# First attention of a two-layer kernel: one more of the four value slots goes from VectorE to ScalarE and GpSimd

## The chip, the cores and the metric

One NeuronCore of a Trainium2 chip runs the whole program. The metric is the device time of one execution in microseconds (us); lower is better. TensorE is called PE in the rows, VectorE DVE, ScalarE ACT, GpSimd POOL.

## The reference

The input is 16 x 512 tokens of 128 numbers. Two layers follow one another, each an attention and a feed-forward part, each with a residual sum and a layer norm. Only the first attention is touched here. It attends, within each token alone, over the H = 4 heads of that token:

```python
q, k, v = (x @ W + b).reshape(b, s, 4, 128)           # for Wq, Wk, Wv
scores  = einsum('bshd,bsgd->bshg', ...) / sqrt(128)  # 4 x 4 per token, with the phases' cosines
attn    = softmax(scores, axis=-1)
out     = einsum('bshg,bsgd->bshd', attn, v)
out     = swapaxes(out, 1, 2).reshape(b, s, 512)
x       = layernorm(x + out @ Wo + bo)
```

The reshape after the swap of axes means that row r of head h's output takes four consecutive tokens, j = 0 to 3, side by side. A mixture of experts, a 16-head attention with rotary positions and a feed-forward part in 4-bit quantization come after it.

## The kernel before

The kernel folds Wv and Wo: for each slot j of the four consecutive tokens TensorE computes z[j] (128 x 512) from the tokens, three groups of 128 columns (g = 1, 2, 3) as differences to g = 0. The attention's result for head h is then a base, plus the sum over the slots j and over g of prob[j, h, g] times the group g of z[j]. The base is the sum of the four slots' g = 0 and stands in the last 128 columns of z[3].

The work is cut into 16 batches of 512 tokens (NB = 16). Each engine runs its own loop `step(b)` over them, in a written order, joined by semaphores only:

- TensorE (L360): `project(b+2)` (eight projections to q and k, three fp16 passes each, two PSUM buffers), `reduce_scores(b+1)` (L320, 32 matmuls that sum the products into scores, first the pair of heads 0 and 1, then 2 and 3), `turn_scores(b+1)` (L329, four transposes) and `values(b+1)` (L344 to L357, the four slots, slot 3 first because it carries the base).
- ScalarE (L404): `exps(b)` (L392), `copy_qk(b+2)` (L382, eight copies of the projections), `scale_last(b)` (L401), `copy_scores(b+1)` (L388). `scale_last` writes for slot 3 the twelve products prob x z, the pieces (three g by four h), to `a_piece` in SBUF.
- VectorE (L470): `softmax(b)` (L432 to L443), with `add_base(b)` (L451, waits for slot 3's values) and the first product q x k of the next batch between its steps; the three other products (L423); then `mix(b, j)` for slots 0, 1 and 2 (L461), twelve multiply-adds each on x_tok, and `add_last(b)` (L468), which adds the summed pieces.
- GpSimd (L487): two additions (L489, L492) that sum the three g of the pieces, 128 x 512 each.

The order of ScalarE's instructions is fixed: the copy of the scores stands behind the pieces, and TensorE's transposes (L329) wait for that copy. The semaphore `piece_done` counts pieces, `piece_sum` the additions, `mix_done` the additions to x_tok.

Of the kernel before, what the change touches and what calls it, by code (L numbers as in the profile page):

```python
# [17 lines left out]
ALU = mybir.AluOpType  # L18
ACT = mybir.ActivationFunctionType
AX = mybir.AxisListType  # L20

P = 128
D = 128
# [128 lines left out]
def attention0_phase(nc, io, per):  # L152
# [16 lines left out]
    with ExitStack() as ctx:  # L169
# [116 lines left out]
        sT = al.sb("a0_sT", [P, S])  # L286
        prob = al.sb("a0_prob", [P, H, H, H])
        row_max, row_sum = al.sb("a0_row_max", [P, H, H]), al.sb("a0_row_sum", [P, H, H])
        piece = al.sb("a0_piece", [P, H - 1, H, D])
        proj = [al.ps(f"a0_proj{i}", [P, S]) for i in range(2)]  # L290
        s_ps = al.ps("a0_s_ps", [P, S])
        st_ps = al.ps("a0_st_ps", [P, H, P])
# [3 lines left out]
        (prod_done, chain, soft, mix_done) = al.sems("a0_dve", "prod chain soft mix")  # L296
        (piece_sum,) = al.sems("a0_pool", "sum")
        block = ctx.enter_context(nc.Block())
        ON_DVE = range(0, H - 1)
        LAST = H - 1  # L300
        PER_J = (H - 1) * H
        MIXES = len(ON_DVE) * PER_J + 2

        @block.tensor
        def _(pe):
            def project(b):
                for n in range(2 * H):
                    wait(pe, qk_done, 2 * H * b + n - 1)
                    w, x = slice(n * D, (n + 1) * D), bass.ds(b * S, S)
                    three_passes(pe, proj[n % 2][:, :], wqk_hi[:, w], wqk_lo[:, w], xT_hi[:, x], xT_lo[:, x]  # L310
                                 ).then_inc(proj_mm, 1)

            def reduce_scores(b):

                wait(pe, sT_done, b)
                for pair in range(0, H, 2):
                    pe.wait_ge(prod_done, H * b + pair + 2)
                    for g in range(H):
                        for h in (pair, pair + 1):
                            mm = pe.matmul(s_ps[h * LANE:(h + 1) * LANE, :], cosw[:, h * H + g, :], prod[:, h, g, :],  # L320
                                           start=(g == 0), stop=(g == H - 1))
                            if g == H - 1:
                                mm.then_inc(s_mm, 1)

            def turn_scores(b):
                pe.wait_ge(sT_done, b + 1)
                wait(pe, soft, 2 * b - 1)
                for j in range(H):
                    mm = pe.transpose(st_ps[:, j, :], sT[:, :].rearrange("p (r j) -> p j r", j=H)[:, j, :], ident[:, :])  # L329
                mm.then_inc(st_mm, 1)  # L330

            def values(b):
                for n, j in enumerate((LAST, *ON_DVE)):
                    if j == LAST:
                        wait(pe, piece_done, PER_J * b)
                        wait(pe, mix_done, MIXES * (b - 1) + 1)
                    else:
                        wait(pe, mix_done, MIXES * (b - 1) + 1 + (j + 1) * PER_J)

                    def tokens(xT, j):  # L340
                        return xT[:, bass.ds(b * S, S)].rearrange("p (r j) -> p j r", j=H)[:, j, :]

                    out = z[j][:, 0:HD - D]
                    pe.matmul(out, tokens(xT_hi, j), wz_hi[:, j, MIXED], start=True, stop=False)  # L344
                    pe.matmul(out, tokens(xT_hi, j), wz_lo[:, j, MIXED], start=False, stop=False)
                    pe.matmul(out, tokens(xT_lo, j), wz_hi[:, j, MIXED], start=False, stop=False)
                    pe.matmul(out, ones_row[:, :], bz_hi[:, j, MIXED], start=False, stop=False)
                    mm = pe.matmul(out, ones_row[:, :], bz_lo[:, j, MIXED], start=False, stop=True)
                    if j == LAST:

                        base = z[j][:, HD - D:HD]
                        for i in range(H):
                            pe.matmul(base, tokens(xT_hi, i), wz_hi[:, i, 0:D], start=(i == 0), stop=False)
                            pe.matmul(base, tokens(xT_hi, i), wz_lo[:, i, 0:D], start=False, stop=False)
                            pe.matmul(base, tokens(xT_lo, i), wz_hi[:, i, 0:D], start=False, stop=False)
                            pe.matmul(base, ones_row[:, :], bz_hi[:, i, 0:D], start=False, stop=False)
                            mm = pe.matmul(base, ones_row[:, :], bz_lo[:, i, 0:D], start=False, stop=(i == H - 1))  # L357
                    mm.then_inc(z_mm, 1)

            def step(b, r):  # L360
                if has(b, 2, NB):
                    project(b + 2)
                if has(b, 1, NB):
                    reduce_scores(b + 1)
                    turn_scores(b + 1)
                    values(b + 1)

            project(0)
            project(1)
            reduce_scores(0)  # L370
            turn_scores(0)
            values(0)
            group_pairs(pe, NB, step)

        @block.scalar
        def _(act):
            def copy_qk(b, r):
                for n in range(2 * H):
                    act.wait_ge(proj_mm, 2 * H * b + n + 1)
                    if n == 0:  # L380
                        wait(act, prod_done, H * (b - 1))
                    act.activation(qkT[:, r, n, :], proj[n % 2][:, :], ACT.Identity, bias=bqk[:, n:n + 1]  # L382
                                   ).then_inc(qk_done, 1)

            def copy_scores(b):
                act.wait_ge(s_mm, H * (b + 1))
                wait(act, st_mm, b)
                act.activation(sT[:, :], s_ps[:, :], ACT.Copy).then_inc(sT_done, 1)  # L388

            def exps(b):  # L390
                act.wait_ge(soft, 2 * b + 1)
                act.activation(prob[:, :, :, :], prob[:, :, :, :], ACT.Exp).then_inc(exp_done, 1)  # L392

            def scale_last(b):

                act.wait_ge(soft, 2 * b + 2)
                act.wait_ge(z_mm, H * b + 1)
                wait(act, mix_done, MIXES * b)
                for g in range(1, H):
                    for h in range(H):  # L400
                        act.activation(piece[:, g - 1, h, :], z[LAST][:, (g - 1) * D:g * D], ACT.Copy,  # L401
                                       scale=prob[:, LAST, h, g:g + 1]).then_inc(piece_done, 1)

            def step(b, r):  # L404
                exps(b)
                if has(b, 2, NB):
                    copy_qk(b + 2, r)
                scale_last(b)
                if has(b, 1, NB):
                    copy_scores(b + 1)  # L410

            copy_qk(0, 0)
            copy_qk(1, 1)
            copy_scores(0)
            group_pairs(act, NB, step)

        @block.vector
        def _(dve):
# [7 lines left out]
            def softmax(b, meanwhile):  # L426
                over_g = [P, H, H, H]
                dve.wait_ge(st_mm, b + 1)
                wait(dve, mix_done, MIXES * b)
                wait(dve, piece_done, PER_J * b)  # L430
                s = st_ps[:, :, :].rearrange("p j (h s) -> p j h s", s=LANE)[:, :, :, 0:H]
                dve.tensor_reduce(row_max[:, :, :], s, AX.X, ALU.max).then_inc(chain, 1)  # L432
                dve.wait_ge(chain, 3 * b + 1)
# [18 lines left out]
                                         ALU.mult, ALU.add).then_inc(mix_done, 1)  # L452

            def mix(b, j):
                dve.wait_ge(z_mm, H * b + j + 2)
                for g in range(1, H):
                    for h in range(H):
                        k = j * PER_J + (g - 1) * H + h
                        dve.wait_ge(mix_done, MIXES * b + max(1, k - H + 2))
                        x = x_tok[:, b * QT + h, :]  # L460
                        dve.scalar_tensor_tensor(x, z[j][:, (g - 1) * D:g * D], prob[:, j, h, g:g + 1], x,  # L461
                                                 ALU.mult, ALU.add).then_inc(mix_done, 1)

            def add_last(b):
                dve.wait_ge(piece_sum, 2 * b + 2)
                dve.wait_ge(mix_done, MIXES * (b + 1) - 1)
                x = x_tok[:, bass.ds(b * QT, QT), :]
                dve.tensor_tensor(x, x, piece[:, 0, :, :], ALU.add).then_inc(mix_done, 1)  # L468

            def step(b, r):  # L470
                if has(b, 1, NB):
# [13 lines left out]
        @block.gpsimd  # L485
        def _(pool):
            def step(b, r):  # L487
                pool.wait_ge(piece_done, PER_J * b + 2 * H)
                pool.tensor_tensor(piece[:, 0, :, :], piece[:, 0, :, :], piece[:, 1, :, :], ALU.add).then_inc(piece_sum, 1)  # L489
                pool.wait_ge(piece_done, PER_J * (b + 1))  # L490
                pool.wait_ge(piece_sum, 2 * b + 1)
                pool.tensor_tensor(piece[:, 0, :, :], piece[:, 0, :, :], piece[:, 2, :, :], ALU.add).then_inc(piece_sum, 1)  # L492
            group_pairs(pool, NB, step)


# [1552 lines left out]
```

## Time and profile before

| | us |
|---|---|
| median of 3 runs | 3135.12 (3133.54 to 3135.82) |
| the profiled execution, its own time | 3134.22 |
| its span in the profile | 3132.5 |
| busy: PE / DVE / ACT / POOL | 2665.1 / 2105.7 / 1926.9 / 2026.0 |
| mean granted TensorE clock, share of full speed | 0.917 |

The first attention's batches lie between about 95 and 436 us of the span; the rest of the program is not changed. All times in the rows are from the start of the span, on the only core. A group of instructions has its busy time and the mean length of one; consecutive instructions overlap, so that the distance from one start to the next is less than the mean length.

### The profile page before, as it was taken

What the parts mean: (1) busy time and instruction counts of PE and PEld (TensorE: products, weight loads), DVE (VectorE), ACT (ScalarE), POOL (GpSimd) and SP (SyncE); (2) the same over time, 40 slices, a digit from 0 to 9 for tenths busy, and PEclk for the clock granted to TensorE, in tenths of its full rate; (3) what the DMA queues carried; (4) which work ended last, traced back from release to release, by engine and by line L of the source; (5) the groups of instructions that cost most, each with busy time, mean ns of one, the idle gap of its engine ahead of it and who ended that gap; (6) DMA issues with size and microseconds to landing.
All of it is one profiled execution on the core that took longest, in us unless ns stands there. A gap on an engine that the chain in (4) does not pass through costs nothing.

```text
span 3132.5 us, 62719 instructions
## 1 busy us (share of the span) xinstructions
PE 2665.1 (85%) x19037; PEld 1492.5 (48%) x19037; DVE 2105.7 (67%) x5348; ACT 1926.9 (62%) x4505; POOL 2026.0 (65%) x2001
## 2 busy tenths in 40 slices
PE   1999944007999289999999999999999999999984
PEld 1333312006999145555555555555555555555542
DVE  5799997003444566777777777777777777777762
ACT  1444412005666477777777777777777777777751
POOL 0011110774555588888888888888888888888741
PEclk8899965558999699999999999999999999999995
DMA  4000006111222222222222222122222222222210
GB/s 122 1 1 0 0 21 234 49 50 59 63 66 63 70 55 65 65 56 65 59 60 67 59 65 65 52 65 65 57 70 60 57 65 59 60 67 56 58 35 7
DMA packets 163937, 181.24 MB, mean 58 GB/s; under 512 B 38128, under 2 KB 101552, under 8 KB 162352
## 3 DMA queue, kind: packets, MB, share of 16 engines
q1 hardware_dynamic: 135856, 151.22, 16.8%
q0 software_dynamic: 8192, 16.79, 2.0%
q10 hardware_dynamic: 19584, 9.44, 1.0%
q8 instruction: 157, 2.57, 0.3%
q14 instruction: 148, 1.21, 0.1%
HBM read 74.04 MB, written 36.18 MB: 35 GB/s over the span
## 4 chain that ended last, share of the span: by engine, by line
PE 62%; issue 1%; DVE 1%; POOL 1%; ACT 1%; DMA 0%; SPq 0%; ACTq 0%; POOLq 0%; DVEq 0%
PE a_turned L1337 17%; PE a_mixed L1349 16%; PE a_score L1327 12%; PE a_work L1299 4%; PE a_work L93 3%; PE a_work L95 3%; PE a_work L94 3%; PE tl_side L1371 2%; PE tl_side L1402 1%; PE tl_side L1408 1%; PE tl_side L1364 1%; PE tl_side L1393 0%; PE tl_side L1382 0%; ACT a_prob L1477 0%; POOL tl_root L1905 0%
## 5 line engine op out<-in xcount | busy, mean ns | idle before, releaser
L1600 DVE CUSTOM_DVE_ANT_0 a_score<-a_score,a_bias 128x512 f32<-128x512 f32 x1024 | 689.0, 714 | 346.7 <-PE a_score L1327 346.7
L1477 ACT ACTIVATE a_prob<-a_score,a_neg_max 128x512 f32<-128x512 f32 x1024 | 692.3, 685 | 41.0 <-DVE a_neg_max L1600 38.7
L1337 PE MATMUL a_turned<-ident,a_prob 128*128 128x128 f32 x4096 | 560.3, 280 | 0.0
L1349 PE MATMUL a_mixed<-a_pT,a_v 128*64 128x512 f32 x2048 | 552.1, 618 | 1.5 <-DVE a_attT L1626 1.5
L1337 PEld LDWEIGHTS a_turned<-ident,a_prob 128*128 128x128 f32 x4096 | 439.3, 141 | 218.3 <-issue 196.7
L1486 ACT ACTIVATE a_pT<-a_turned 128x512 f32<-128x512 f32 x512 | 305.8, 597 | 367.6 <-PE a_turned L1337 364.6
L1872 POOL TENSOR_TENSOR a_qk_lo<-a_qk,a_qk_hi 128x512 f16<-128x512 f32 x256 | 297.2, 1161 | 178.9 <-ACT a_qk_hi L1493 178.3
L1863 POOL TENSOR_TENSOR a_qk<-a_qk,a_cc 128x512 f32<-128x512 f32 x256 | 327.0, 1277 | 48.8 <-DMA a_qk_sw<-a_qk 48.5
L1610 DVE COPY a_pT<-a_turned 128x512 f32<-128x512 f32 x512 | 350.9, 685 | 1.3 <-PE a_turned L1337 1.3
L1866 POOL TENSOR_TENSOR a_qk<-a_qk,a_qk_sw 128x512 f32<-128x512 f32 x256 | 325.7, 1272 | 20.1
L1864 POOL TENSOR_TENSOR a_qk_sw<-a_qk_sw,a_ss 128x512 f32<-128x512 f32 x256 | 326.8, 1277 | 0.0
L489 POOL TENSOR_TENSOR a_piece<-a_piece 128x512 f32<-128x512 f32 x16 | 25.7, 1609 | 379.1 <-ACT a_piece L401 379.1
L856 POOL TENSOR_TENSOR moe_h_lo<-moe_h,moe_h_hi 128x512 f16<-128x512 f32 x144 | 163.5, 1156 | 152.3 <-ACT moe_h_hi L932 152.3
L1327 PEld LDWEIGHTS a_score<-a_qk_hi 64*128 64x128 f16 x1024 | 49.3, 93 | 426.1 <-ACT a_prob L1477 313.6
L960 DVE TENSOR_TENSOR moe_rT_lo<-moe_rT_ps,moe_rT_hi 128x256 f16<-128x256 f32 x72 | 30.6, 424 | 302.3 <-ACT moe_rT_hi L919 302.3
L1327 PE MATMUL a_score<-a_qk_hi 64*128 64x512 f16 x1024 | 200.5, 388 | 11.9 <-POOL a_qk_lo L1872 8.1
L1477 ACT ACTIVATION_READ_ACCUMULATOR a_prob<-a_score,a_neg_max 128x1 f32 x1024 | 209.1, 204 | 0.0
L1327 PE MATMUL a_score<-a_qk_hi,a_qk_lo 64*128 64x512 f16 x1024 | 195.2, 378 | 0.0
L1327 PE MATMUL a_score<-a_qk_lo,a_qk_hi 64*128 64x512 f16 x1024 | 195.1, 378 | 0.0
L809 POOL DMA_INDIRECT moe_rows<-x_tok,moe_dest x128 | 122.8, 960 | 102.9 <-issue 102.9
L867 PE MATMUL moe_rT_ps<-ident,moe_in 128*128 128x128 f32 x144 | 29.5, 287 | 187.6 <-DMA moe_in<-moe_rows 187.6
L1349 PEld LDWEIGHTS a_mixed<-a_pT,a_v 128*64 128x64 f32 x2048 | 101.7, 135 | 149.4 <-issue 105.2
(308 smaller groups left out, 6178.9 us busy)
## 6 DMA issues: line engine op xcount, KB each, us to landing
a_qk_sw<-a_qk SPq DMA_DIRECT2D x1024, 64.0 KB, 2.2
a_rden_bc<-a_rden_rows SPq DMA_DIRECT2D x256, 128.0 KB, 2.9
moe_rows<-moe_zero SPq DMA_DIRECT2D x9, 1024.0 KB, 12.2
moe_in<-moe_rows SPq DMA_DIRECT2D x72, 128.0 KB, 2.1
moe_results<-moe_res ACTq DMA_DIRECT2D x72, 128.0 KB, 2.0
a_rden_rows<-a_rden_T SPq DMA_DIRECT2D x512, 1.0 KB
ld_stage<-in_xT_dram SPq DMA_DIRECT2D x16, 256.0 KB, 2.8
x_rows<-x_tok SPq DMA_DIRECT2D x16, 256.0 KB, 2.3
```

What stands on the lines that cost most here:

```text
L856: pool.tensor_tensor(h_lo[:, r, 2 * hf:2 * hf + 2, :], h32[:, hf, :].rearrange("p (c s) -> p c s", c=2), h_hi[:, r, 2 * hf:2 * hf + 2, :], ...
L1327: mm = pe.matmul(score[(2 * n + h) % 3][:, :], wq[rows, r, 0, q], xk[rows, r, 1, :], start=(a == 0), stop=(a == 2))
L1337: mm = pe.transpose(turned[h][:, c, :], prob[:, p % 2, h, c * P:(c + 1) * P], ident[:, :])
L1349: mm = pe.matmul(mixed[d, :], v32[:, c, d], pT[:, r, h, c, :], start=(c == 0), stop=(c == QT - 1))
L1477: act.activation(prob[:, p % 2, h, :], score[(2 * n + h) % 3][:, :], ACT.Exp, bias=neg_max[:, p, h:h + 1], scale=-1.0, accum_out=sums[:, g ...
L1486: act.activation(pT[:, g % 2, 0, :, p * P:(p + 1) * P], turned[0][:, :, :], ACT.Copy).then_inc(pT0_done, 1)
L1600: dve.tensor_tensor_reduce(out=bank[:, :], in0=bank[:, :], in1=bias[:, 2 * g + h, j:j + S], scale=-UNSCALE, scalar=BIG, op0=ALU.add, op1=A ...
L1610: dve.tensor_copy(pT[:, g % 2, 1, :, p * P:(p + 1) * P], turned[1][:, :, :]).then_inc(pT1_done, 1)
L1863: pool.tensor_tensor(a, a, cc[:, :], ALU.mult).then_inc(rope_step, 1)
L1864: pool.tensor_tensor(y, y, ss[:, :], ALU.mult).then_inc(rope_step, 1)
L1866: pool.tensor_tensor(a, a, y, ALU.add).then_inc(rope_step, 1)
L1872: pool.tensor_tensor(qk_lo[:, r, m, :], qk32[:, r, m, :], qk_hi[:, r, m, :], ALU.subtract).then_inc(rope_lo_done, 1)
```

## The change

`ON_DVE` shrinks from slots 0, 1, 2 to slots 0, 1. Slot 2 (`NEXT`) is now treated as slot 3 (`LAST`): ScalarE writes twelve pieces for it, behind slot 3's. GpSimd sums six groups of pieces with five additions, one after the other. VectorE loses twelve of its 36 multiply-adds for each batch and adds the sum as before. TensorE computes the values in the order 3, 2, 0, 1. The buffer `a_piece` is twice as large.

```diff
-        piece = al.sb("a0_piece", [P, H - 1, H, D])
+        piece = al.sb("a0_piece", [P, 2, H - 1, H, D])
...
-        ON_DVE = range(0, H - 1)
+        ON_DVE = range(0, H - 2)
         LAST = H - 1
+        NEXT = H - 2
         PER_J = (H - 1) * H
         MIXES = len(ON_DVE) * PER_J + 2
+        SUMS = 2 * (H - 1) - 1
...
-                for n, j in enumerate((LAST, *ON_DVE)):
+                for n, j in enumerate((LAST, NEXT, *ON_DVE)):
                     if j == LAST:
-                        wait(pe, piece_done, PER_J * b)
+                        wait(pe, piece_done, 2 * PER_J * b - PER_J)
                         wait(pe, mix_done, MIXES * (b - 1) + 1)
+                    elif j == NEXT:
+                        wait(pe, piece_done, 2 * PER_J * b)
...
             def scale_last(b):
                 act.wait_ge(soft, 2 * b + 2)
-                act.wait_ge(z_mm, H * b + 1)
                 wait(act, mix_done, MIXES * b)
-                for g in range(1, H):
-                    for h in range(H):
-                        act.activation(piece[:, g - 1, h, :], z[LAST][:, (g - 1) * D:g * D], ACT.Copy,
-                                       scale=prob[:, LAST, h, g:g + 1]).then_inc(piece_done, 1)
+                for n, j in enumerate((LAST, NEXT)):
+                    act.wait_ge(z_mm, H * b + n + 1)
+                    for g in range(1, H):
+                        for h in range(H):
+                            act.activation(piece[:, n, g - 1, h, :], z[j][:, (g - 1) * D:g * D], ACT.Copy,
+                                           scale=prob[:, j, h, g:g + 1]).then_inc(piece_done, 1)
...
             def add_last(b):
-                dve.wait_ge(piece_sum, 2 * b + 2)
+                dve.wait_ge(piece_sum, SUMS * (b + 1))
...
-                pool.wait_ge(piece_done, PER_J * b + 2 * H)
-                pool.tensor_tensor(piece[:, 0, :, :], piece[:, 0, :, :], piece[:, 1, :, :], ALU.add).then_inc(piece_sum, 1)
-                pool.wait_ge(piece_done, PER_J * (b + 1))
-                pool.wait_ge(piece_sum, 2 * b + 1)
-                pool.tensor_tensor(piece[:, 0, :, :], piece[:, 0, :, :], piece[:, 2, :, :], ALU.add).then_inc(piece_sum, 1)
+                total = piece[:, 0, 0, :, :]
+                for n in range(1, SUMS + 1):
+                    pool.wait_ge(piece_done, 2 * PER_J * b + (n + 1) * H)
+                    if n > 1:
+                        pool.wait_ge(piece_sum, SUMS * b + n - 1)
+                    pool.tensor_tensor(total, total, piece[:, n // (H - 1), n % (H - 1), :, :], ALU.add).then_inc(piece_sum, 1)
```

## Rows read from the trace of the kernel before

**Rows 1.** Busy time by stretch: length, PE, PEld, DVE, ACT, POOL, clock, DMA.
```profile
350.00:400.00 50.00, 46.95 (x248) 16.63 (x244) 49.41 (x128) 19.23 (x46) 8.07 (x6) 1.00 0.00 1
```
**Rows 2.** Groups from 90 to 440 us: busy, mean ns; idle before, releaser.
```profile
L401 ACT ACTIVATE a_piece<-a_z,a_prob 128x128 f32<-128x128 f32 x192 | 51.1, 405 | 4.2 <-DVE a_prob L443 4.2
...
L320 PEld LDWEIGHTS a_s_ps<-a_prod,a_cosw 128*32 128x32 f32 x512 | 26.1, 111 | 76.4 <-issue 67.6 <-DVE a_prod L423 8.6
...
L329 PE MATMUL a_st_ps<-ident,a_sT 128*128 128x128 f32 x64 | 12.0, 310 | 12.4 <-ACT a_sT L388 12.4
```
**Rows 3.** Timeline of ACT: start, length, idle before with its releaser.
```profile
104.29 0.60 ACT L388 ACTIVATE a_sT<-a_s_ps 128x512 f32<-128x512 f32 x1 [6.28 <-PE a_s_ps L320]
...
123.34 0.60 ACT L388 ACTIVATE a_sT<-a_s_ps 128x512 f32<-128x512 f32 x1 [1.56 <-PE a_s_ps L320]
...
140.47 3.19 ACT L401 ACTIVATE a_piece<-a_z,a_prob 128x128 f32<-128x128 f32 x12
...
206.72 0.60 ACT L388 ACTIVATE a_sT<-a_s_ps 128x512 f32<-128x512 f32 x1 [3.29 <-PE a_s_ps L320]
...
221.07 3.19 ACT L401 ACTIVATE a_piece<-a_z,a_prob 128x128 f32<-128x128 f32 x12
227.73 0.60 ACT L388 ACTIVATE a_sT<-a_s_ps 128x512 f32<-128x512 f32 x1 [3.47 <-PE a_s_ps L320]
...
246.26 3.20 ACT L401 ACTIVATE a_piece<-a_z,a_prob 128x128 f32<-128x128 f32 x12
251.02 0.60 ACT L388 ACTIVATE a_sT<-a_s_ps 128x512 f32<-128x512 f32 x1 [1.56 <-PE a_s_ps L320]
...
270.15 0.60 ACT L388 ACTIVATE a_sT<-a_s_ps 128x512 f32<-128x512 f32 x1 [1.56 <-PE a_s_ps L320]
...
287.36 3.19 ACT L401 ACTIVATE a_piece<-a_z,a_prob 128x128 f32<-128x128 f32 x12
...
395.21 0.60 ACT L388 ACTIVATE a_sT<-a_s_ps 128x512 f32<-128x512 f32 x1 [3.41 <-PE a_s_ps L320]
...
417.15 0.60 ACT L388 ACTIVATE a_sT<-a_s_ps 128x512 f32<-128x512 f32 x1 [8.32 <-PE a_s_ps L320]
```
**Rows 4.** Timeline of PE, one batch, from the transposes to the first projection.
```profile
207.45 0.75 PE L329 MATMUL a_st_ps<-ident,a_sT 128*128 128x128 f32 x4 [0.81 <-ACT a_sT L388]
...
210.91 0.21 PE L357 MATMUL a_z<-a_bz_lo,a_ones_row 1*128 1x128 f16 x1
...
214.17 0.39 PE L93 MATMUL a_proj<-xT_hi,a_wqk_hi 128*128 x1
```
**Rows 5.** Timeline of DVE, one batch in the middle and the last two.
```profile
217.28 6.69 DVE L423 TENSOR_TENSOR a_prod<-a_qkT 128x2048 f32<-128x2048 f32 x3
223.89 9.39 DVE L461 SCALAR_TENSOR_TENSOR x_tok<-a_z,a_prob,x_tok 128x128 f32 x36
...
402.04 0.68 DVE L451 SCALAR_TENSOR_TENSOR x_tok<-a_z,x_tok 128x512 f32<-128x512 f32 x1
...
405.63 7.77 DVE L423 TENSOR_TENSOR a_prod<-a_qkT 128x2048 f32<-128x2048 f32 x3
413.32 9.38 DVE L461 SCALAR_TENSOR_TENSOR x_tok<-a_z,a_prob,x_tok 128x128 f32<-128x128 f32 x36
...
434.87 0.69 DVE L468 TENSOR_TENSOR x_tok<-x_tok,a_piece 128x512 f32<-128x512 f32 x1
```
**Rows 6.** Timeline of POOL, the two additions of one batch, then one of batch 14.
```profile
248.50 1.28 POOL L489 TENSOR_TENSOR a_piece<-a_piece 128x512 f32<-128x512 f32 x1 [22.05 <-ACT a_piece L401]
249.87 1.27 POOL L492 TENSOR_TENSOR a_piece<-a_piece 128x512 f32<-128x512 f32 x1
...
407.88 3.37 POOL L489 TENSOR_TENSOR a_piece<-a_piece 128x512 f32<-128x512 f32 x1 [13.87 <-ACT a_piece L401]
```
**Rows 7.** Stretches of 1 us, PE alone: length, busy, clock, DMA, GB/s.
```profile
128.00:129.00 1.00, 1.00 (x6) 0.85 0.00 0
...
231.00:232.00 1.00, 1.00 (x9) 0.55 0.00 0
```

More of the change, by code:

```diff
@@ L429, in softmax @@
                 wait(dve, mix_done, MIXES * b)
-                wait(dve, piece_done, PER_J * b)
+                wait(dve, piece_done, 2 * PER_J * b)
                 s = st_ps[:, :, :].rearrange("p j (h s) -> p j h s", s=LANE)[:, :, :, 0:H]
@@ L454, in mix @@
             def mix(b, j):
-                dve.wait_ge(z_mm, H * b + j + 2)
+                dve.wait_ge(z_mm, H * b + j + 3)
                 for g in range(1, H):
@@ L464, in add_last @@
             def add_last(b):
-                dve.wait_ge(piece_sum, 2 * b + 2)
+                dve.wait_ge(piece_sum, SUMS * (b + 1))
                 dve.wait_ge(mix_done, MIXES * (b + 1) - 1)
                 x = x_tok[:, bass.ds(b * QT, QT), :]
-                dve.tensor_tensor(x, x, piece[:, 0, :, :], ALU.add).then_inc(mix_done, 1)
+                dve.tensor_tensor(x, x, piece[:, 0, 0, :, :], ALU.add).then_inc(mix_done, 1)
             def step(b, r):
```

## The prediction, as it stood before the changed kernel ran

> **What bounds the kernel now.** The change lies wholly in the first attention, some 340 of 3132 us, so I read that stretch and no other. The first view is the busy time by stretch: between 350 and 400 us VectorE is busy 49.41 of 50 us, TensorE 46.95, ScalarE 19.23, GpSimd 8.07 [rows 1]. VectorE has no slack; the reader should see also that TensorE has hardly any, so a lighter VectorE can only give what lies between the two. The second view, the timelines, gives that distance. I take one instruction for each batch as a clock: the copy of the scores, L388. While VectorE sets the pace, two copies are 227.73 - 206.72 = 21.0 us apart. After a delay TensorE catches up, and then the distance is 251.02 to 270.15, 19.1 us, and 104.29 to 123.34, 19.05 [rows 3]: that is TensorE's own round. So even a VectorE that cost nothing would save 1.9 us for a batch.
>
> The third view is what waits on what inside a round. TensorE's round has one link through ScalarE: the scores are summed (L320), ScalarE copies them (L388), TensorE turns them (L329). TensorE idles 0.81 us in each batch for that copy (12.4 us in 16) and only 8.6 us in all for the products [rows 2, 4]. ScalarE writes the pieces just ahead of that copy. In the caught-up round the pieces start at 246.26 and the copy at 251.02, 4.76 us later, with ScalarE idle for 1.56 of them [rows 3]. That 1.56 us is all the room there is for more pieces.
>
> **VectorE's part: removed.** 36 multiply-adds take 9.39 us, 0.26 each [rows 5]; twelve fewer are 3.1 us for a batch, 50 us in 16. VectorE's round falls from 21.0 to 17.9 us and is no bound any more. By itself this would give the whole 1.9 us for a batch.
>
> **ScalarE's part: added, and on the path.** Twelve pieces take 3.19 us with 0.405 for the last, so one starts every (3.19 - 0.405) / 11 = 0.253 us [rows 2, 3]. Twenty-four hold the engine for 24 x 0.253 = 6.07 us before it can copy the scores, against the 4.76 us after which TensorE is ready. The copy is late by 1.31 us. The new round, from copy to copy: 0.73 to the transposes (206.72 to 207.45), 6.72 to the first projection (to 214.17), 6.90 to the first piece (to 221.07), 6.07 for the pieces [rows 3, 4] = 20.42 us, at full clock. The added wait of ScalarE for the second slot's values costs nothing, since these were made a batch earlier. The larger buffer and TensorE's other order cost nothing either: the pieces are done before the transposes that precede the values.
>
> **GpSimd's part.** Five additions in place of two. Alone they start 1.37 us apart (248.50, 249.87) [rows 6]. The first starts 2.25 us behind the first piece (405.63, when the probabilities free ScalarE, to 407.88 [rows 5, 6]), so the sum is ready 2.25 + 5 x 1.37 = 9.1 us behind it, which is 3.03 us behind the copy of the scores. With the addition to x_tok (0.7) and the softmax's first two steps (0.5) VectorE reaches the base addition some 4.2 to 4.4 us behind the copy. There it has to wait for slot 3's values anyway: 0.73 + 3.66 (207.45 to the end of L357 at 211.12) = 4.39 us [rows 4]. So the longer sum is just hidden. If it came 1 us later the products would come 1 us later, and TensorE, which now idles 1.31 us more, would still cover it.
>
> The trace shows what GpSimd's additions and VectorE's products do to one another: in batch 14, where pieces start at once, an addition takes 3.37 us in place of 1.28 [rows 6], and three products 7.77 in place of 6.69 [rows 5], that is 1.08 more. In the other batches products are over before the additions: base addition at 4.39 behind the copy, products done 11.28 - 1.08 = 10.2 later (402.04 to 413.32 [rows 5]), at 14.6; the first addition at 14.35 + 2.25 = 16.6. The Trainium skill (SBUF — State Buffer, "SBUF: two separate sides") says that a VectorE instruction with two SBUF inputs and a GpSimd instruction that reads SBUF exclude each other, the second waiting until the first is over. The rows of batch 14 agree (3.37 for 1.28); by that rule five additions moved under the products would cost about an addition's 1.28 us for each collision, which is a rival below.
>
> **The sum at full clock.** Fourteen rounds, 104.29 to 395.21, took 290.92 us [rows 3]. At 20.42 they take 285.9: -5.0 us. The last round (no projection) stays with VectorE, but starts earlier: 0.73 + 3.66 + 11.28 (402.04 to 413.32) + 3.83 (413.32 to 417.15) = 19.5 against 21.94 [rows 3 to 5]: -2.4. The end: before, 434.87 - 417.15 = 17.7; after, 4.39 to the base, 1.36 to the probabilities (405.63 - 402.04 less a product of 2.23), then 2.25 + 6.85 for GpSimd's sum, 14.9: -2.8 [rows 3, 5]. The last 24 multiply-adds (6.3) lie under that sum. Together -10.2 us.
>
> **The clock, which takes it back.** The copy-to-piece part of a round is 14.35 us at full clock (206.72 to 221.07). In three of the fourteen rounds it was longer: 123.34 to 140.47, 17.13; 227.73 to 246.26, 18.53; 270.15 to 287.36, 17.21 [rows 3]. That is 2.8, 4.2 and 2.9 us, 9.8 in all, 3.3 each. In each the granted clock fell to half, 1.2 GHz, inside the values (0.85 in the microsecond at 128, 0.55 in that at 231 [rows 7]). Before, VectorE went on through these dips and TensorE caught up in 19.1 us rounds: they cost nothing. Afterwards values and projections are on the path and nobody waits with work in store: each dip costs its whole 3.3 us. And the conditions for one get worse. All three began 3.4 to 5.4 us behind the copy, that is behind TensorE's idle 0.81 us, four transposes and short matmuls. That idle time becomes 0.81 + 1.31 = 2.12 us in every round, 2.6 times as long. The Trainium skill (TensorE: Matmul & The Clock Gate, "What's actually happening") says that the throttled state is the default and that activity releases it; the rows agree in direction, as the falls stand behind the thinnest stretch of the round.
>
> How many dips is the unknown. Bounds: none (-10.2 us), and one in each of fourteen rounds (14 x 3.3 = 46, +36). As many as before, three: -0.4. In proportion to the idle time: 3 x 2.6 = 7.9. I take six, between the three seen and the proportional 7.9 and nearer the latter: 6 x 3.3 = 19.7, less 10.2, +9.5. Against the profiled execution's 3134.22, which lies 0.9 under the median of its three runs, this is 3143.7; I say 3144.
>
> **The rivals.** A, the forecast: ScalarE's pieces lengthen TensorE's round and the dips, five or more, cost more than the shorter round gives. 3141 to 3160. Chance 0.5.
> B, the same chain, but dips as rare as before (two to four): 3134.2 - 10.2 + 6.6 to 13.1 = 3131 to 3137, no difference. For it: the copy came 0.81 late in all sixteen rounds, and thirteen had no dip behind it. Chance 0.27.
> C, the other side: the steadier round, set by TensorE and ScalarE alone, never or once meets a dip. 3124 to 3127. It decides where not more than one dip in fourteen rounds is seen. Against it: two of three came in or after rounds in which TensorE was the pace. Chance 0.18.
> D, GpSimd's additions fall under the products after all, because a late softmax moves them: three collisions x 1.08 put VectorE back to 17.9 + 3.2 = 21.1 us, the round of before, and the time to 3134 or, with dips, 3140. Against it: 2 us between products and additions. Chance 0.05.
>
> **Range and chances.** About 0.2%, 6.3 us, is what a measurement of this kernel can tell from no change. Faster by more than that (at most one dip): 0.18. Within it (two to five dips, or D): 0.3. Slower (more): 0.52. The range reaches from one dip, 3127, to eleven, 3134.2 - 10.2 + 36 = 3160; the forecast's own is 3139 to 3156.
>
> **What would show it.** Right: copies L388 20.4 us apart at full clock; ScalarE with no idle time between the last piece and the copy; TensorE idle 2.1 us before L329, released by ScalarE; VectorE idle before the base addition, released by the values; additions 1.3 us long except in batch 14; more microseconds at half clock between 100 and 400 us, each dip visible as a round of 23 to 25 us. Wrong: rounds near 19.1 us (pieces cheaper than 0.253), rounds of 21 us with VectorE never idle (D), or fewer than three dips (C). Nothing beyond 436 us should change but the start of everything there.

## The result, and the profile after

| | before | after |
|---|---|---|
| median, us | 3135.47 (3133.54 to 3138.69, 4 runs) | 3180.27 (3161.84 to 3192.88, 4 runs) |
| the profiled execution's own time | 3134.22 | 3174.07 |
| its span | 3132.5 | 3172.3 |

The changed kernel is slower: ratio 1.014, 95% interval 1.0106 to 1.0173, some 45 us. It also scatters by 31 us where the kernel before scatters by 5. The forecast, 3144 with a range of 3127 to 3160, had the sign right, and the rise of 9 us that it gave was far too small. A dip below is a stretch in which the granted clock is at 1.2 GHz (0.50 in the rows) in place of 2.4.

First the busy times in the attention, of the kernel before, with the columns of [rows 1]:

```profile
105.00:390.00 285.00, 269.26 (x1378) 93.88 (x1380) 277.18 (x621) 128.83 (x302) 35.92 (x26) 0.96 0.00 0
```

The same stretch of the kernel after:

```profile
105.00:390.00 285.00, 254.26 (x1210) 85.13 (x1207) 209.71 (x419) 149.97 (x410) 75.08 (x60) 0.84 0.00 0
```

VectorE is relieved, from 277 to 210 us busy, and nothing came of it: in the same time TensorE issued 1210 matmuls in place of 1378, and its granted clock fell from 0.96 to 0.84.

Next, round by round. A round lasts from one copy of the scores to the next; each row is such a stretch, with its length, TensorE's busy time and matmuls, the granted clock, DMA share and GB/s. Before, the three rounds with a dip and some of their neighbours:

```profile
123.34:145.23 21.89, 20.91 (x100) 0.84 0.00 0
145.23:164.61 19.38, 18.17 (x100) 1.00 0.00 1
...
206.72:227.73 21.01, 19.78 (x100) 1.00 0.00 0
227.73:251.02 23.29, 22.23 (x100) 0.78 0.00 1
251.02:270.15 19.13, 17.93 (x100) 1.00 0.00 0
270.15:292.12 21.97, 21.02 (x100) 0.84 0.00 0
292.12:311.59 19.47, 18.28 (x100) 1.00 0.00 0
```

After:

```profile
105.73:126.01 20.28, 17.91 (x100) 1.00 0.00 1
126.01:152.12 26.11, 23.96 (x100) 0.74 0.00 0
152.12:176.83 24.71, 22.44 (x100) 0.79 0.00 1
176.83:202.90 26.07, 23.58 (x100) 0.74 0.00 1
202.90:228.92 26.02, 23.73 (x100) 0.74 0.00 0
228.92:256.28 27.36, 25.09 (x100) 0.69 0.00 0
256.28:276.94 20.66, 17.93 (x100) 1.00 0.00 1
276.94:297.49 20.55, 17.91 (x100) 1.00 0.00 0
297.49:318.14 20.65, 17.93 (x100) 1.00 0.00 0
318.14:338.71 20.57, 17.93 (x100) 1.00 0.00 0
338.71:363.46 24.75, 22.24 (x100) 0.79 0.00 0
363.46:388.28 24.82, 22.19 (x100) 0.79 0.00 0
388.28:414.36 26.08, 23.57 (x100) 0.74 0.00 0
414.36:439.21 24.85, 22.30 (x100) 0.79 0.00 1
```

Read three things here. At full clock a round is 20.6 us, against 20.42 forecast and 21.0 before. Nine of the fourteen rounds have a dip to half clock, where three had one. And a dip costs 4.1 to 6.8 us. Before, a round with a dip lost at most 4.2 and the next one, at 19.1 to 19.5, gave it back against VectorE's 21.0; here nothing is given back, since the round after is 20.6 or has a dip itself. Fourteen rounds take 439.21 - 105.73 = 333.5 us against 290.9 [rows 3]: 14 x 20.6 = 288.4, so -2.5 at full clock, and +45.1 in nine dips, 5.0 each. The last batch and the end give back 3.7 (from the 15th copy to the end of L468 before, L473 after: 434.87 + 0.69 - 395.21 = 40.35; 475.20 + 0.69 - 439.21 = 36.68), and the first copy, which stands ahead of all pieces, is 1.4 later (in the ten profiled executions it lies between 102.7 and 105.7): 1.4 + 42.6 - 3.7 = 40.3, against the 39.85 between the two profiled executions.

The dips themselves, TensorE alone in stretches that lie wholly inside one (PE busy, then clock). Two of the kernel before:

```profile
129.00:135.25 6.25, 6.25 (x17) 0.50 0.00 0
231.25:241.25 10.00, 10.00 (x33) 0.50 0.01 2
```

Two of the kernel after:

```profile
127.50:140.75 13.25, 13.25 (x49) 0.50 0.00 0
230.00:246.50 16.50, 16.50 (x57) 0.50 0.00 0
```

In steps of 0.25 us, the three dips of the fourteen rounds before last 7, 10 and 7 us and begin 3.4 to 5.4 us behind the copy of the scores. The nine after last 10, 14 or 17 us and begin 0.7 to 3.6 us behind it.

The link itself, in ScalarE's timeline at full clock (L406 and L392 are L401 and L388 of the kernel before):

```profile
270.94 6.31 ACT L406 ACTIVATE a_piece<-a_z,a_prob 128x128 f32<-128x128 f32 x24
276.94 0.79 ACT L392 ACTIVATE a_sT<-a_s_ps 128x512 f32<-128x512 f32 x1
281.40 0.26 ACT L396 ACTIVATE a_prob<-a_prob 128x64 f32<-128x64 f32 x1 [3.68 <-DVE a_prob L439]
```

Twenty-four pieces, then the copy with no idle time before it, 6.00 us behind the first piece. TensorE, on the other side of the link, first in a round with a dip, then in one at full clock (to compare with [rows 4]):

```profile
203.83 0.75 PE L331 MATMUL a_st_ps<-ident,a_sT 128*128 128x128 f32 x4 [2.24 <-ACT a_sT L392]
...
213.79 0.61 PE L93 MATMUL a_proj<-xT_hi,a_wqk_hi 128*128 x1
...
277.86 0.75 PE L331 MATMUL a_st_ps<-ident,a_sT 128*128 128x128 f32 x4 [2.24 <-ACT a_sT L392]
284.59 0.39 PE L93 MATMUL a_proj<-xT_hi,a_wqk_hi 128*128 x1
```

It waits 2.24 us for ScalarE, not 0.81. From the transposes to the first projection it takes 6.73 us at full clock and 9.96 in the dip. The waits of all batches (us in total, times, longest) say the same:

```profile
DVE x_tok L473 <- POOL a_piece L498: 70.7, 15, 7.0
...
PE a_st_ps L331 <- ACT a_sT L392: 32.5, 16, 2.2
...
DVE x_tok L456 <- PE a_z L361: 20.1, 16, 2.6
```

VectorE now stands idle for 70.7 us at GpSimd's sum and for 20.1 us at the values. This looks like the cause and isn't. The wait for the sum is VectorE's longest, but behind it, before the base addition, VectorE has to wait once more, for TensorE:

```profile
273.18 6.68 POOL L498 TENSOR_TENSOR a_piece<-a_piece 128x512 f32<-128x512 f32 x5 [13.99 <-ACT a_piece L406]
280.00 0.69 DVE L473 TENSOR_TENSOR x_tok<-x_tok,a_piece 128x512 f32 x1 [2.46 <-POOL a_piece L498]
281.70 0.69 DVE L456 SCALAR_TENSOR_TENSOR x_tok<-a_z,x_tok 128x512 f32 x1 [0.33 <-PE a_z L361]
```

The margin is narrow: 0.33 us at full clock. In the kernel before, the first row of the waits did not exist and the second stood at 12.4 [rows 2].

### The profile page after: what moved, and what is told of

The parts are those of the page before. It is cut to its first block, busy times and chain, and to the rows that moved or that the text cites. A ratio compares the mean times of both kernels' runs of the same rounds, so it can differ in the third digit from the quotient of the medians.

```text
span 3172.3 us, 62729 instructions
## 1 busy us (share of the span) xinstructions
PE 2689.3 (85%) x19037; PEld 1495.4 (47%) x19037; DVE 2056.4 (65%) x5156; ACT 1977.0 (62%) x4697; POOL 2087.5 (66%) x2049
## 4 chain that ended last, share of the span: by engine, by line
PE 61%; issue 1%; DVE 1%; POOL 1%; ACT 1%; DMA 0%; SPq 0%; ACTq 0%; POOLq 0%; DVEq 0%
PE a_turned L1343 16%; PE a_mixed L1355 16%; PE a_score L1333 12%; PE a_work L1305 4%; PE a_work L93 3%; PE a_work L95 3%; PE a_work L94 3%; PE tl_side L1377 2%; PE tl_side L1408 1%; PE tl_side L1414 1%; PE tl_side L1370 1%; PE tl_side L1399 0%; PE tl_side L1388 0%; ACT a_prob L1483 0%; POOL tl_root L1911 0%
## 5 line engine op out<-in xcount | busy, mean ns | idle before, releaser
L498 POOL TENSOR_TENSOR a_piece<-a_piece 128x512 f32<-128x512 f32 x80 | 105.6, 1321 | 368.0 <-ACT a_piece L406 361.4
L1872 POOL TENSOR_TENSOR a_qk<-a_qk,a_qk_sw 128x512 f32<-128x512 f32 x256 | 326.0, 1273 | 20.1
L386 ACT ACTIVATE a_qkT<-a_proj,a_bqk 128x512 f32<-128x512 f32 x128 | 86.2, 687 | 153.8 <-PE a_proj L95 152.6
```

Source lines behind the costliest of these rows:

```text
L1872: pool.tensor_tensor(a, a, y, ALU.add).then_inc(rope_step, 1)
```

## The experiments

The forecast's chain (the pieces delay the copy, TensorE idles longer, the idle time brings dips, and the dips cost the time) was to be told from three other causes: GpSimd's longer sum, VectorE no longer setting the pace, and the values' short matmuls by themselves.

**ScalarE alone.** To the kernel before, twelve further pieces that nobody uses; everything else stays, the output too.

```diff
+        spare = al.sb("a0_spare", [P, H - 1, H, D])
...
                 for g in range(1, H):
                     for h in range(H):
                         act.activation(piece[:, g - 1, h, :], ...).then_inc(piece_done, 1)
+                for g in range(1, H):
+                    for h in range(H):
+                        act.activation(spare[:, g - 1, h, :], z[LAST][:, (g - 1) * D:g * D], ACT.Copy,
+                                       scale=prob[:, LAST, h, g:g + 1]).then_inc(piece_done, 1)
```

(The waits on `piece_done` count 24 for a batch.)

> The kernel before, with ScalarE alone loaded: twelve further scalings of slot 3 into a spare buffer that nobody adds up, between the pieces and the copy of the scores. VectorE keeps its 36 multiply-adds, GpSimd its two additions; output unchanged. Theory (the pieces delay the copy, TensorE idles longer ahead of the transposes, and the clock falls there): dips to half clock in some ten rounds as in the changed kernel, each costing 3 us or more beyond VectorE's 21.0 us round; 3160 to 3185. Rival (the loss comes from GpSimd's longer sum or VectorE's new waits): 3135, at most 3 us away, and three dips. Rival (only the longer ScalarE stretch, no dips): the round stays at 21.0, 3135.

Measured: 3190.45 us, ratio 1.0181 (1.0164 to 1.0198), 5 us above the expected range. The loss is there, whole, with VectorE doing all its 36 multiply-adds, GpSimd its two additions and TensorE the values in their old order. Six executions gave 3149.5, 3189.3, 3196.6, 3191.6, 3149.0 and 3192.6; the profiled one is one of the quick ones. It shows four dips, not ten. Its other rounds take 20.6 us, not 21.0: TensorE and ScalarE go round quicker than VectorE, which falls behind until the next dip. Four neighbouring rounds:

```profile
186.60:207.23 20.63, 19.10 (x100) 1.00 0.00 0
207.23:231.95 24.72, 22.22 (x100) 0.79 0.00 0
231.95:258.05 26.10, 23.82 (x100) 0.74 0.00 0
258.05:278.61 20.56, 17.93 (x100) 1.00 0.00 0
```

So the same program differs by 40 to 48 us between executions. Only the quick kind has a trace; the mean granted clock of the whole execution, 0.915 in the two quick ones and 0.896 to 0.899 in the four others, says that these spent more time in dips. The two rivals at 3135 fall.

**VectorE alone.** To the kernel before, slot 2's multiply-adds left out, so that slot 2's contribution is missing from the output; TensorE still computes its values, last.

```diff
-        ON_DVE = range(0, H - 1)
+        ON_DVE = range(0, H - 2)
...
-                for n, j in enumerate((LAST, *ON_DVE)):
+                for n, j in enumerate((LAST, *ON_DVE, H - 2)):
```

> The kernel before, with VectorE alone relieved: slot 2's twelve multiply-adds are left out and nobody does them (its contribution is missing from the output); TensorE still computes slot 2's values. Theory: TensorE's own round of 19.1 us shows, the idle time ahead of the transposes stays 0.8 us, dips in four or five of fourteen rounds at 3 to 4 us each: 3134 - 27 - 5 + 16 = 3118, between 3105 and 3130. Rival (dips come whenever VectorE no longer sets the pace, whatever idle time TensorE has): ten dips, about 3145.

Measured: 3111.12 us, ratio 0.9919 (0.9902 to 0.9935). This is the gain that the change could have had. The wait of L329 for the copy stays 12.4 us in sixteen, rounds are 19.1 us, and five of fourteen have a dip, each of 2.8 to 2.9 us:

```profile
284.82:303.93 19.11, 17.91 (x100) 1.00 0.00 0
303.93:325.89 21.96, 20.89 (x100) 0.84 0.00 0
325.89:345.00 19.11, 17.91 (x100) 1.00 0.00 0
```

VectorE not setting the pace does not bring ten dips. It makes a dip cost its full size. That is 2.8 us for these dips, which last 7 us, and 5.0 in the mean for those of the changed kernel, which last 10 to 17.

**The idle time filled.** To the changed kernel, eight matmuls of 512 columns between the scores' sum and the transposes.

```diff
             def turn_scores(b):
+                if has(b, 1, NB):
+                    pe.wait_ge(qk_done, 2 * H * (b + 2))
+                    for _ in range(8):
+                        pe.matmul(proj[1][:, :], xT_hi[:, 0:P], xT_hi[:, 0:S], start=True, stop=True)
                 pe.wait_ge(sT_done, b + 1)
```

> The changed kernel, with eight matmuls of 512 columns (1.7 us at full clock) on a projection buffer that is free at that time, between the summing of the scores and the transposes, where TensorE idles 2.1 us; their result is not used. Theory (that idle time brings the clock down): dips vanish or fall to three or fewer, rounds 20.6 us throughout, 3134 - 10 + 3 = 3127, up to 3135 with three dips. Rival (the values' short matmuls alone bring it down): ten dips stay, 3170 to 3185.

Measured: 3133.45 us (10 runs), ratio 0.9998 (0.9988 to 1.0008); 47 us quicker than the changed kernel by work that is thrown away. In the profiled execution no round has a dip. Four neighbouring rounds:

```profile
207.03:227.55 20.52, 19.74 (x110) 1.00 0.00 0
227.55:248.15 20.60, 19.74 (x110) 1.00 0.00 0
248.15:268.69 20.54, 19.76 (x110) 1.00 0.00 0
268.69:289.32 20.63, 19.75 (x110) 1.00 0.00 0
```

Same order of work, same ScalarE and GpSimd, same 20.6 us, and the 45 us are gone: they were the dips', and the values' short matmuls alone do not bring these. TensorE's idle time before the transposes is 0.38 us here. The profiled execution took 3128.46, about what the sum at full clock wants. It is the quickest of the ten, and the median lies 5 higher; the granted clock, 0.923 in the profiled one and 0.918 to 0.921 in the others, suggests a dip or two in those, but none of them has a trace. The eight matmuls fill the gap and also add work to the round; no run puts them in another place, so which of the two keeps the clock up is not shown.

**Half of it.** Four such matmuls in place of eight.

> The changed kernel with four of the eight matmuls (0.85 us of the 2.1 us idle), for a dose. Theory: idle time left about 1.2 us, dips between the ten of none and the none of eight: three to six, 3140 to 3160. Rival (it is enough that some matmuls stand there): no dips, 3128 to 3135; rival (the gap must be full): ten dips, 3175 to 3185.

Measured: 3138.67 us, ratio 1.0013 (0.9998 to 1.0027), 3128.3 to 3147.5, just under the expected range; three dips in the profiled execution (3144.6). Four matmuls give most of what eight give. That four give less than eight is not shown, as the two intervals overlap.

**The copy ahead of slot 2's pieces.** In the changed kernel ScalarE writes slot 3's pieces, copies the scores, then writes slot 2's.

```diff
-                scale_last(b)
+                scale_last(b, 0)
                 if has(b, 1, NB):
                     copy_scores(b + 1)
+                scale_last(b, 1)
```

> The changed kernel, with ScalarE's copy of the scores moved between slot 3's and slot 2's pieces. Theory: the copy is no longer late, idle time ahead of the transposes back to 0.8 us, but GpSimd's sum ends some 5 us behind the copy and VectorE's products then about 20.3 us from round to round: 3120 to 3135 with three to five dips. Rival (order of ScalarE is not the cause): near 3180 as the changed kernel.

Measured: 3142.96 us, ratio 1.0025 (1.0016 to 1.0035). The order of ScalarE is worth 37 us: TensorE idles 0.8 us again, and four dips of 10 us are seen. But the time lies above the expected range, as the rounds are 21.2 us, longer than the 20.3 expected. Now GpSimd's sum does set the pace; VectorE's idle time before the addition says so:

```profile
215.70 0.69 DVE L475 TENSOR_TENSOR x_tok<-x_tok,a_piece 128x512 f32 x1 [3.43 <-POOL a_piece L500]
```

and the base addition, 1.4 us later, waits for nothing. The longer sum that was hidden in the changed kernel is late as soon as the copy is not.

**Fewer pieces.** Only slot 2's g = 1 moves (16 pieces, three additions), or g = 1 and 2 (20 pieces, four additions). VectorE does the rest of slot 2 last, behind ScalarE's reads of it, and TensorE computes slot 2 last.

```diff
+        MORE = 1                              # 2 for twenty pieces
+        REST = (H - 1 - MORE) * H
+        PIECES = PER_J + MORE * H
+        MIXES = len(ON_DVE) * PER_J + REST + 2
+        SUMS = H - 1 + MORE - 1
...
-                for n, j in enumerate((LAST, NEXT, *ON_DVE)):
+                for n, j in enumerate((LAST, *ON_DVE, NEXT)):
...
-                    for g in range(1, H):
+                    for g in range(1, H if n == 0 else MORE + 1):
```

> Only one third of slot 2 moves: ScalarE writes 16 pieces, GpSimd adds three times, VectorE keeps 32 multiply-adds; the moved group is slot 2's g = 1, and VectorE does slot 2's rest last. Theory (ScalarE has 1.3 us to spare ahead of the copy, more than four pieces): no delay of the copy, idle time ahead of the transposes 0.8 us, round 20.0 us set by VectorE, 16 rounds x 1.04 = -17, of which dips take back about 3: 3121, between 3116 and 3130. Rival (any further piece on ScalarE lengthens TensorE's round and brings dips): 3140 or more.

Measured: 3121.43 us, ratio 0.9965 (0.9951 to 0.9979). The copy again waits for TensorE, and TensorE's wait for the copy is again 12.4 us in sixteen. The rounds of 19.97 and 19.85 us are VectorE's. The profiled execution (3130.36, the slowest of five) has six dips, more than the few that were expected; the rounds between them, at 19.1 to 19.2, regain part of the loss, as before the change.

Twenty pieces, four additions:

> Two thirds of slot 2 move: 20 pieces, four additions, 28 multiply-adds. Theory: the copy is 0.3 us late, round 19.4 us at full clock set by TensorE and ScalarE, idle time 1.1 us, dips in five to eight rounds at 3 to 4 us: 3134 - 25 + 22 = 3131, between 3118 and 3142. Rival (dips come only with the idle time of two us): three dips at most, 3110 to 3120.

Measured: 3122.46 us, ratio 0.9957 (0.9943 to 0.9971), rounds of 19.5 us and five dips, at 2.8 us but for one of 4.1. Smaller in size than expected, and the result 9 us better. The last four dips come at equal distance, one in every third round, 61.4 us apart. Three of these rounds:

```profile
184.72:207.09 22.37, 20.90 (x100) 0.85 0.00 1
...
246.22:268.60 22.38, 20.90 (x100) 0.85 0.00 0
...
307.74:330.11 22.37, 20.97 (x100) 0.85 0.00 0
```

Twenty pieces, and three matmuls of 512 columns ahead of the transposes:

> As the one with twenty pieces, with three matmuls of 512 columns (0.64 us) in the idle time ahead of the transposes; their result is not used. Theory: dips fall to three or fewer, round 19.4: 3134 - 25 + 0 to 10 = 3109 to 3120. Rival (filling that gap matters only when it is two us long): same as without them, within 4 us.

Measured: 3118.63 us, ratio 0.9946 (0.993 to 0.9963). Four dips remain, again one in every third round, where three or fewer were expected, and 3.8 us against the same without the matmuls is within the scatter: this step is not shown. Its median is the lowest of a complete version, 0.5% under the kernel before and 62 us under the change. Whether it beats the two above can't be told from these runs.

All profiled executions side by side, over the same fourteen rounds (idle: the longest wait of TensorE for the copy in a middle round; length: time at half clock):

| | idle, us | round, us | dips | length, us |
|---|---|---|---|---|
| before | 0.8 | 21.0 | 3 | 7 to 10 |
| VectorE alone | 0.8 | 19.1 | 5 | 7 |
| sixteen pieces | 0.8 | 19.9 | 6 | 7 to 10 |
| copy first | 0.8 | 21.2 | 4 | 10 |
| twenty pieces | 1.2 | 19.5 | 5 | 7 to 10 |
| twenty and three matmuls | 0.4 | 19.5 | 4 | 7 |
| four matmuls | 1.2 | 20.6 | 3 | 7 to 14 |
| eight matmuls | 0.4 | 20.6 | 0 | none |
| ScalarE alone (a quick one) | 2.2 | 20.6 | 4 | 10 to 14 |
| after | 2.2 | 20.6 | 9 | 10 to 17 |

The idle time does not order the number of dips: 0.4 us stands beside four dips and beside none. It goes with their length: dips of 14 and 17 us are seen only where it is 1.2 us or more. How many come also hangs on something that these runs do not isolate; the equal distance of the dips with twenty pieces is the plainest sign of it. A count from one profiled execution is to be read with that in mind.

## Why the prediction was wrong

**Right: what bounds.** TensorE's own round of 19.1 us, the room of 1.9 us and the link through ScalarE were read rightly: with VectorE alone relieved, rounds are 19.1 and the gain 24 us.

**Right: the pieces, the copy and the round.** 6.00 us from first piece to copy (6.07 forecast), idle time 2.24 (2.12), round 20.6 (20.42). The small rest is the copy, recorded as 0.79 in place of 0.60 when it stands directly behind the pieces.

**Right: GpSimd.** The sum was forecast 9.1 us behind the first piece and 3.0 behind the copy; the trace has it 8.9 and 2.9 behind (270.94 and 276.94 to 279.86), hidden under the wait for the values. The additions fall under the products only in batch 14, where five take 10.90 us against 6.9 at the end:

```profile
450.98 10.90 POOL L498 TENSOR_TENSOR a_piece<-a_piece 128x512 f32<-128x512 f32 x5 [8.59 <-ACT a_piece L406]
468.27 6.90 POOL L498 TENSOR_TENSOR a_piece<-a_piece 128x512 f32<-128x512 f32 x5 [6.39 <-ACT a_piece L406]
```

The Trainium skill's rule of the shared pair (SBUF — State Buffer, "SBUF: two separate sides") agrees with these rows: 10.90 us where five additions under no products take 6.9. It did not decide anything here. Rival D falls.

**Right in sign, too large: the last round.** -2.4 was forecast for it and -2.8 for the end. The end came as forecast (475.20 - 460.25 = 14.95, forecast 14.9). The last round gave only -0.9: it was 21.04 us and not 19.5, as its values stood in a dip, a case that the term left out.

**Wrong: the number of dips.** "I take six, between the three seen and the proportional 7.9." Nine came in fourteen rounds of the profiled execution. The step took dips for events that fall on each round alike and alone, in number with the idle time. The rows show series: five in a row, four rounds free, four in a row. With ScalarE alone loaded, the quick execution, at the same 2.24 us, had two pairs. Why a series starts and ends is open. Each execution has its own count: the mean granted clock of the four falls from 0.910 to 0.898 as their time rises from 3161.84 to 3192.88, and so comes the scatter of 31 us. Six was a choice between two numbers, and no row of the kernel before could settle it.

**Wrong: the size of a dip.** "Each dip costs its whole 3.3 us" was taken from dips behind 0.81 us of idle time. Behind 2.24 us they begin earlier in the round and last longer, 10 to 17 us against 7 to 10. In the round shown, nearly all of the values and over half of the projections lie at half clock (L93 at 0.61 to 0.63 us from 213.79 to 218.89, where 0.39 is full clock): 9.96 - 6.73 = 3.2 us are lost ahead of the first projection and 2.2 behind it. The mean of the nine is 5.0. Per microsecond of half clock the price is the same, about 0.4 us (2.8 for 7, 4.1 for 10, 6.8 for 17); it was the length that the forecast carried over. The term should have been 9 x 5.0 = 45 where 6 x 3.3 = 20 stood. This 25 us is the greater part of the miss in the profiled execution (3174.07 against 3143.7); the other 5 are the last round, the round's 0.2 us and the start. The median, 6 us above, takes in two executions at a still lower granted clock (0.900 and 0.898 against 0.903).

The upper bound, one dip in every round, was priced at +36 with the same 3.3; at 5.0 it is some +60. The slowest run, 3192.88, is +59. The range was cut at 3160 because both the size was taken for known and the count for a mean. The mechanism was the forecast's, rival A, and the runs bear it out in both directions: load on ScalarE alone makes the whole loss, and matmuls in the idle time take it away.

The Trainium skill (TensorE: Matmul & The Clock Gate, "What's actually happening") puts it as activity that releases the throttle. The run with eight filling matmuls, at clock 1.00 in fourteen rounds, agrees. By that rule the thing to ask of a delay is how long it leaves TensorE without work, and not only whether it lies on the path.

## What to carry to other kernels

When work moves to an engine with much idle time, ask where in that engine's written order the work stands and what is behind it: ScalarE was 38% busy and had 1.56 us to spare at the place in question [rows 3], for six pieces and not for twelve. A delay on TensorE's path costs itself and also the clock of the work behind it; price a dip by the length that it can have where it will now begin, and with series of them, not by the mean of those that were seen under cover. Move only what fits in the gap (16 pieces: 0.35% quicker), and if a gap must stay, cheap matmuls in it can be worth far more than they cost (47 us here).

## What the runs showed of the hardware that was not expected

The dips to half clock can come in series, five and four in a row here, or at equal distance, every third round of 19.5 us. One program's executions can fall into groups: 3149 and 3189 to 3197 us for the kernel with ScalarE alone loaded. With 2.24 us of idle time ahead of the transposes a dip lasted 10 to 17 us and cost 4.1 to 6.8; with 0.81 us and rounds paced by TensorE (VectorE alone) it lasted 7 and cost 2.8 to 2.9. An activation that copies 128 x 512 from PSUM is recorded as 0.79 us directly behind a run of short ones (276.94, while the last of them ends at 277.25), against 0.60 after a pause.
